# A graph layer on one core: the store of the result moved from the start to the end of SyncE's turn

## The chip, the cores and the metric
The kernel runs on one core of a Trainium2 chip. The time is the device time of one execution in microseconds (us). Five engines work side by side, each on its own list of instructions in order, and wait for one another by semaphores: TensorE (PE, matrix products), VectorE (DVE), ScalarE (ACT), GpSimd (POOL) and SyncE (SP), which here only issues DMA transfers. A core has 16 DMA engines that move the data.

## The reference
There are 50,000 nodes with 256 features each and 25,000 edges. Each edge sends a message from its two ends; the messages are averaged per source node and go, with the node's own features, through a gated recurrent update, a normalization, a residual and a second normalization.

```python
h = jnp.concatenate([x[row], x[col]], axis=-1)
msgs = jax.nn.silu(h @ W1.T + b1) @ W2.T + b2
agg = jax.ops.segment_sum(msgs, row, num_segments=n_nodes)
cnt = jax.ops.segment_sum(jnp.ones((row.shape[0], 1), x.dtype), row, num_segments=n_nodes)
agg = agg / (cnt + 1e-08)
gi = agg @ w_ih.T + b_ih
gh = x @ w_hh.T + b_hh
r = jax.nn.sigmoid(i_r + h_r)
z = jax.nn.sigmoid(i_z + h_z)
n = jnp.tanh(i_n + r * h_n)
x_new = (1.0 - z) * n + z * x
...
return gamma * (x_new - mu) / jnp.sqrt(var + 1e-05) + beta
```

The output is `_layernorm(x + <that>)`, in float32.

## The kernel before
The work has two stages. The first runs over 196 tiles of 128 edges: it gathers the rows of both ends, computes the messages (already multiplied by the input weights of the update) and stores them in the DRAM tensor `messages`. The second stage runs over 196 pairs of node blocks, a block being 128 nodes, and is the one that the change touches.

For a pair the second stage does this, by engine:
- GpSimd gathers the rows of `messages` that belong to the pair into `mg` (`gather_rows`, L347), forms `xb` = features plus beta (`add_beta`, L413) and two inverse standard deviations by a power (L420, L428).
- SyncE loads the counts (two rows of `oh`, L324), the transposed features `xts` (L329) and the features `xs` (L334), and stores the finished pair from `yy` to `out_y` (`store_y`, L338).
- TensorE sums the messages of a node by a product with a one-hot matrix (`segment_sum`) and adds the products with the hidden weights `whh`, half 0 and half 1 of the pair, all into the PSUM tiles `banks`.
- ScalarE scales the sums (`mean_scale`, L542), takes the sigmoids of both halves (`gates0`, `gates1`, L530), the tanh (L548), the squares for the second variance (`squares`, L564) and the last normalization (`last_norm`, L554). Both `squares` and `last_norm` write into `yy`; what `squares` writes there is overwritten by `last_norm`.
- VectorE does the rest: `gated_h` (writes `rhn`, L852), `n_input` (`npre`, L858), the difference with `nt`, the statistics (`st`, L916) and their aggregate (`ag`, L922), the residual `uu` and small steps between them.

The order of all this is written by hand. On each engine `node_turns` (L235) walks through turns; in turn t it runs the parts of a list one after the other, each for pair t + its lag. SyncE's list holds `store_y` with lag -7, the counts and `xts` with lag +3 and `xs` with lag +2. On ScalarE `squares` has lag -4, behind it `gates1` has lag 0 and `last_norm`, first in a turn, lag -6. On VectorE `gated_h` comes first with lag -1, and `aggregate1` near the end with lag -1. On GpSimd `add_beta` is last with lag -2. On SyncE turns 12 to 191 run as a hardware loop of four turns each, the others are written out.

Most tiles of the stage have QU = 4 buffers, indexed by pair modulo 4. So `squares` of pair q writes into the buffer of `yy` out of which pair q - 4 was stored, and waits for the landing of that store by the semaphore `n_stored` (L562). SyncE's issue of a transfer also waits: the load of `xs` for pair q + 4 waits until `xb` and the difference of pair q have been computed (L332, L333), `xts` and the counts wait for TensorE (L328, L323), the store waits for `n_y`, which `last_norm` counts up (L337). `add_beta` of pair q waits for the aggregate of pair q + 1 on VectorE.

Of the kernel before, what the change touches and what calls it, by code (L numbers as in the profile page):

```python
# [63 lines left out]
def gnn_layer(nc, x, xt, src, dst, w1t, b1, w2, b2, wiht, whht, bih, bhh, gamma, beta, consts, out):  # L64
# [4 lines left out]
    with ctx:  # L69
# [165 lines left out]
        def node_turns(eng, parts, first, last):  # L235
            def step(q, u):
                for part, lag in parts:
                    if not isinstance(q, int) or 0 <= q + lag < PAIRS:
                        part(q + lag, (u + lag) % QU)

            head = QU * (-(min(lag for _, lag in parts) // QU) + 1)
            tail = PAIRS - QU * -(-max(lag for _, lag in parts) // QU)
            for q in range(first, head):
                step(q, q % QU)
            with eng.Fori(head // QU, tail // QU) as g:
                for u in range(QU):
                    step(g * QU + u, u)
            for q in range(tail, PAIRS + last):
                step(q, q % QU)
# [13 lines left out]
        def _(sp):  # L263
# [75 lines left out]

            sp.wait_ge(cn_put, 16 * len(CHUNKS))  # L340
            sp.wait_ge(tab_ready, 1)
            node_turns(sp, ((store_y, -7), (load_counts, 3), (load_x, 3), (load_rows, 2)), first=-3, last=7)
            for s in range(QU):
                sp.wait_ge(n_stored[s], 16 * TURNS)

# [788 lines left out]
```

## Time and profile before

| | |
|---|---|
| median of 3 runs | 2368.65 us (2368.18 to 2369.07) |
| profiled execution, own time | 2368.18 us |
| its span | 2366.2 us |
| mean granted clock of TensorE | 0.991 |
| busy shares | PE 96%, DVE 84%, ACT 63%, POOL 61% |
| instructions | 46,571 |
| DMA | 521.09 MB, 220 GB/s in the mean |

The span runs from the first to the last instruction of the profiled execution. An engine's busy time counts its instructions alone, and for SyncE nothing is counted, since it only waits and issues. An engine at 96% of the span is close to being the limit by itself, but with two stages of different mix the share of each stage has to be looked at. A landing is the moment at which a transfer's semaphore is complete, counted from the start of its issue.

### The profile page before, as it was taken

How to read it: one execution, taken by the hardware profiler on the slowest of the kernel's cores; microseconds unless marked ns; L12 is line 12 of the kernel's file. 1: busy time of each engine (PE TensorE's matmuls, PEld its weight loads, DVE VectorE, ACT ScalarE, POOL GpSimd, SP SyncE). 2: the span in 40 equal slices, each digit the busy share in tenths (PEclk: the TensorE clock that was granted, in tenths of full speed). 3: DMA queues.
4: the chain of work that ended last, by engine and by line, in shares of the span. 5: the costliest groups of instructions: out<-in, count | busy, mean ns of one | idle time of the engine just before them, and what ended most of it. 6: DMA issues, size and time to landing. Idle time of an engine off the chain costs nothing.

```text
span 2366.2 us, 46571 instructions
## 1 busy us (share of the span) xinstructions
PE 2278.3 (96%) x10226; PEld 1620.5 (68%) x10226; DVE 1993.6 (84%) x6129; ACT 1500.4 (63%) x2959; POOL 1437.9 (61%) x1479
## 2 busy tenths in 40 slices
PE   6999999999999998899999999999999999999995
PEld 4888888888888886566666666666666666666663
DVE  6777777777777776599999999999999999999998
ACT  3444444444444444477777777777777777777776
POOL 5444444444444441577777777777777777777774
PEclk9999999999999999899999999999999999999998
DMA  4666666666666665666766666666666666666663
GB/s 150 232 231 230 230 231 231 231 228 230 230 229 228 230 232 201 209 222 227 227 227 226 224 229 223 225 222 222 215 223 225 225 223 220 227 219 225 224 217 112
DMA packets 192885, 521.09 MB, mean 220 GB/s; under 512 B 51393, under 2 KB 53977, under 8 KB 192857
## 3 DMA queue, kind: packets, MB, share of 16 engines
q1 hardware_dynamic: 116752, 313.91, 37.1%
q0 software_dynamic: 75264, 206.47, 27.1%
q10 hardware_dynamic: 840, 0.40, 0.1%
q8 instruction: 9, 0.15, 0.0%
q14 instruction: 20, 0.16, 0.0%
HBM read 468.80 MB, written 206.73 MB: 285 GB/s over the span
## 4 chain that ended last, share of the span: by engine, by line
PE 39%; DVE 24%; POOL 16%; issue 16%; DVEq 2%; POOLq 1%; DMA 1%; ACT 0%; SPq 0%; ACTq 0%
PE banks L938 35%; POOL rs L420 6%; POOL mg L347 5%; PE banks L950 4%; DVE zd L869 3%; DVE xn L875 3%; DVE st L916 3%; POOL rs L428 3%; DVE rhn L852 3%; DVE diff L864 3%; DVE tg L880 2%; POOL xb L413 2%; DVE uu L891 2%; DVE ag L922 2%; DVE oh L843 2%
## 5 line engine op out<-in xcount | busy, mean ns | idle before, releaser
L938 PE MATMUL banks<-whh,xts 128*128 128x512 f32 (+1 forms) x3136 | 1089.5, 485 | 0.0
L938 PEld LDWEIGHTS banks<-whh,xts 128*128 128x128 f32 x3136 | 552.2, 190 | 312.5 <-issue 281.8
L347 POOL DMA_INDIRECT mg<-messages,rows_now x392 | 467.9, 1194 | 171.2 <-issue 80.3
L347 POOL DMA_INDIRECT xsrc<-in_x,src_now x196 | 187.1, 954 | 419.3 <-PE banks L950 412.0
L413 POOL TENSOR_TENSOR xb<-xs,betab 128x512 f32<-128x512 f32 x196 | 250.6, 1279 | 198.5 <-DVE ag L922 198.5
L938 PE MATMUL banks<-mg,oh 128*128 128x512 f32 (+1 forms) x1568 | 323.6, 348 | 35.6 <-DVE npre L858 17.6
L480 ACT ACTIVATE msg<-banks 128x512 fp32r<-128x512 f32 (+1 forms) x392 | 192.6, 491 | 244.3 <-PE banks L938 217.1
L542 ACT ACTIVATE banks<-banks,rcount 128x768 f32<-128x768 f32 x392 | 326.7, 871 | 32.2 <-PE banks L938 22.5
L938 PEld LDWEIGHTS banks<-mg,oh 128*128 128x128 f32 x1568 | 253.8, 189 | 126.8 <-issue 75.0
L645 DVE TENSOR_TENSOR msg<-banks,msg 128x512 fp32r<-128x512 f32 (+1 forms) x392 | 200.0, 552 | 152.2 <-ACT msg L480 152.2
L554 ACT ACTIVATE yy<-uu,nmr,rs 128x256 f32<-128x256 f32 x392 | 214.0, 593 | 169.1 <-DVE nmr L911 169.1
L938 PE MATMUL banks<-bias_hn,ones 128*128 128x256 f32 x392 | 266.9, 681 | 0.0
L938 PE MATMUL banks<-wsh,silh 128*128 128x512 f32 (+1 forms) x784 | 264.1, 337 | 2.8 <-DVE msg L645 2.8
L938 PE MATMUL banks<-wsl,silh 128*128 128x512 f32 (+1 forms) x784 | 263.8, 337 | 0.0
L938 PE MATMUL banks<-wsh,sill 128*128 128x512 f32 (+1 forms) x784 | 263.2, 336 | 0.0
L530 ACT ACTIVATE rz<-banks 128x512 f32<-128x512 f32 x392 | 229.0, 584 | 4.8 <-PE banks L938 4.8
L347 POOL DMA_INDIRECT xdst<-in_x,dst_now x196 | 186.5, 951 | 65.1 <-issue 64.8
L548 ACT ACTIVATE nt<-npre 128x512 f32<-128x512 f32 x196 | 123.9, 632 | 155.3 <-DVE npre L858 155.3
L461 ACT ACTIVATE eh<-banks 128x512 fp32r<-128x512 f32 x196 | 117.4, 599 | 164.7 <-PE banks L950 154.5
L564 ACT ACTIVATE yy<-uu,nm 128x256 f32<-128x256 f32 x392 | 194.7, 503 | 2.5 <-DVE nm L900 2.5
L891 DVE SCALAR_TENSOR_TENSOR uu<-tg,rs,xb 128x256 f32<-128x256 f32 x392 | 173.7, 481 | 0.0
L880 DVE SCALAR_TENSOR_TENSOR tg<-xn,ag,gammab 128x256 f32<-128x256 f32 x392 | 171.2, 478 | 0.0
(128 smaller groups left out, 4151.6 us busy)
## 6 DMA issues: line engine op xcount, KB each, us to landing
messages<-msg SPq DMA_DIRECT2D x196, 772.0 KB, 3.3
xts<-in_xt SPq DMA_DIRECT2D x196, 256.0 KB, 6.7
xs<-in_x SPq DMA_DIRECT2D x196, 256.0 KB, 3.6
out_y<-yy SPq DMA_DIRECT2D x196, 256.0 KB, 3.5
mg<-messages,rows_now POOLq DMA_INDIRECT x392, 7.5
xsrc<-in_x,src_now POOLq DMA_INDIRECT x196, 3.5
xdst<-in_x,dst_now POOLq DMA_INDIRECT x196, 2.9
oh<-counts SPq DMA_DIRECT2D x196, 2.0 KB
```

Source lines behind the costliest of these rows:

```text
L347: nc.gpsimd.indirect_dma_start(out=dst_tile, out_offset=None, in_=rows, in_offset=bass.IndirectOffsetOnAxis(ap=table, axis=0), bounds_chec ...
L413: nc.gpsimd.tensor_tensor(out=xb[:, u, :], in0=xs[:, u, :], in1=betab[:, :], op=ALU.add)\
L420: nc.gpsimd.tensor_tensor(out=rs1[:, u - 1:u + 1, :].rearrange("p q h -> p (q h)"), in0=ve1[:, u - 1:u + 1, :].rearrange("p q h -> p (q h) ...
L480: nc.scalar.activation(msg[:, u % EU, n0:n1], p_g[:, part, 0:n1 - n0], ACT.Copy).then_inc(e_gh[part], 1)
L530: nc.scalar.activation(rz[:, u % 2, h, :], pn[u % 2][:, h, 0, :], ACT.Sigmoid).then_inc(S[f"n_rz{h}"], 1)
L542: nc.scalar.activation(sums_now, sums_now, ACT.Copy, scale=rcount[:, bass.ds(q * 2 + h, 1)])\
L554: last = nc.scalar.activation(yy[:, u, h * D:(h + 1) * D], uu[:, u, h * D:(h + 1) * D], ACT.Identity, bias=nmr[:, u, h:h + 1], scale=rs2[: ...
L564: last = nc.scalar.activation(yy[:, u, h * D:(h + 1) * D], uu[:, u, h * D:(h + 1) * D], ACT.Square, bias=nm2[:, u, h:h + 1], accum_out=sq2 ...
L645: nc.vector.tensor_tensor(msg[:, u % EU, HALF + n0:HALF + n1], p_g[:, part, 0:n1 - n0], msg[:, u % EU, n0:n1].bitcast(f32), ALU.subtract). ...
L880: last = nc.vector.scalar_tensor_tensor(out=tg[:, u % 2, h * D:(h + 1) * D], in0=xn[:, u, h * D:(h + 1) * D], scalar=ag1[:, u, h, 0:1], in ...
L891: last = nc.vector.scalar_tensor_tensor(out=uu[:, u, h * D:(h + 1) * D], in0=tg[:, u % 2, h * D:(h + 1) * D], scalar=rs1[:, u, h:h + 1], i ...
L938: return nc.tensor.matmul(out_, lhsT, rhs, start=start, stop=stop, skip_group_check=skip)
```

## The change
The list that `node_turns` walks on SyncE gets another order: `store_y` stands last instead of first. The lags, the first and last turn, and all the waits are the same.

```diff
             sp.wait_ge(cn_put, 16 * len(CHUNKS))
             sp.wait_ge(tab_ready, 1)
-            node_turns(sp, ((store_y, -7), (load_counts, 3), (load_x, 3), (load_rows, 2)), first=-3, last=7)
+            node_turns(sp, ((load_counts, 3), (load_x, 3), (load_rows, 2), (store_y, -7)), first=-3, last=7)
             for s in range(QU):
                 sp.wait_ge(n_stored[s], 16 * TURNS)
```

On SyncE the first turn of the hardware loop reads before, from the jump into the loop on (`oh`, `xts` and `xs` are loads, `out_y` is the result, and the names behind "waits" are the semaphores):

```order
L245 UNCONDITIONAL_BRANCH
L245 ISA
L338 ISA [waits n_y]
L338 DMA out_y<-yy 128x512
L324 ISA [waits n_sg1]
L324 DMA oh<-counts 2x256
L329 ISA [waits n_mm]
L329 DMA xts<-in_xt 128x512
L190 REGISTER_ALU
L334 ISA [waits n_xb,n_diff]
L334 DMA xs<-in_x 128x512
```

And in the changed kernel, on the same engine from the same jump on:

```order
L245 UNCONDITIONAL_BRANCH
L245 ISA
L324 ISA [waits n_sg1]
L324 DMA oh<-counts 2x256
L329 ISA [waits n_mm]
L329 DMA xts<-in_xt 128x512
L190 REGISTER_ALU
L334 ISA [waits n_xb,n_diff]
L334 DMA xs<-in_x 128x512
L337 REGISTER_ALU
L338 ISA [waits n_y]
L338 DMA out_y<-yy 128x512
```

The store of a turn now stands behind the three loads of that turn, the last of which waits for `n_xb` and `n_diff`. Around the loop's start, where the written-out turns end, the difference on SyncE is this (a leading - is a row of before alone, + of the changed kernel alone):

```order
 L329 DMA xts<-in_xt 128x512 [waits n_mm]
 L334 DMA xs<-in_x 128x512 [waits n_xb,n_diff]
+L338 DMA out_y<-yy 128x512 [waits n_y]
 L245 UNCONDITIONAL_BRANCH
 L245 ISA
-L338 ISA [waits n_y]
-L338 DMA out_y<-yy 128x512
 L324 ISA [waits n_sg1]
 L324 DMA oh<-counts 2x256
```

A load of `xs` is followed by a store in both kernels. The store behind it belonged to the next turn before, and belongs to the same turn now, so at the same place in the queue the pair that is stored is one lower. The lists of the other four engines have the same rows in both kernels.

## Rows read from the trace of the kernel before

**Rows 1.** The page's summary: busy us, share, instructions; VectorE in 40 slices.
```profile
PE 2278.3 (96%) x10226; PEld 1620.5 (68%) x10226; DVE 1993.6 (84%) x6129; ACT 1500.4 (63%) x2959; POOL 1437.9 (61%) x1479
...
DVE  6777777777777776599999999999999999999998
```

**Rows 2.** Table of stretches: from:to, length, busy of each engine, PEclk, DMA share, GB/s.
```profile
4.50:990.00 985.50, 945.90 (x5247) 774.99 (x5247) 697.66 (x2155) 461.73 (x823) 428.51 (x517) 0.99 0.61 223
900.00:1000.00 100.00, 77.11 (x339) 57.29 (x337) 57.67 (x138) 43.90 (x72) 33.44 (x34) 0.90 0.56 204
1000.00:2300.00 1300.00, 1280.73 (x4786) 812.22 (x4785) 1230.80 (x3772) 987.40 (x2026) 970.73 (x920) 1.00 0.68 223
```

**Rows 3.** DMA issues from 1000 to 2300 us: KB each, median us to landing.
```profile
xs<-in_x SPq DMA_DIRECT2D x184, 256.0 KB, 3.6
...
out_y<-yy SPq DMA_DIRECT2D x183, 256.0 KB, 3.6
```

**Rows 4.** Waits, 1000 to 2300 us: who <- for whom, us in total, times, longest.
```profile
POOL xb L413 <- DVE ag L922: 165.4, 184, 1.6
ACT yy L554 <- DVE nmr L911: 159.3, 183, 1.9
...
PE banks L938 <- DVE npre L858: 17.2, 47, 1.0
```

**Rows 5.** Waits of SyncE's queue, 1000 to 2300 us.
```profile
SPq L190 <- POOL xb L413: 887.8, 184, 5.9
```

**Rows 6.** Timeline of SyncE, two turns: start us, duration us, what.
```profile
1497.33 0.33 SPq L334 DMA_DIRECT2D xs<-in_x  x1
1498.24 0.35 SPq L338 DMA_DIRECT2D out_y<-yy  x1
...
1504.94 0.33 SPq L334 DMA_DIRECT2D xs<-in_x  x1
1505.53 0.44 SPq L338 DMA_DIRECT2D out_y<-yy  x1
1506.23 0.26 SPq L324 DMA_DIRECT2D oh<-counts  x1
...
1511.80 0.33 SPq L334 DMA_DIRECT2D xs<-in_x  x1
```

**Rows 7.** Timeline of ScalarE, same turn; in brackets idle before, and releaser.
```profile
1507.58 0.51 ACT L564 ACTIVATE yy<-uu,nm 128x256 f32<-128x256 f32 x1
...
1508.56 0.59 ACT L530 ACTIVATE rz<-banks 128x512 f32<-128x512 f32 x1
...
1511.66 0.63 ACT L548 ACTIVATE nt<-npre 128x512 f32<-128x512 f32 x1 [0.45 <-DVE npre L858]
```

**Rows 8.** Landings of `out_y`: all, 1000 to 1500, 2000 to 2300, 1505 to 1548.
```profile
DMA to landing us min/median/max: 2.0/3.5/7.8
...
DMA to landing us min/median/max: 2.7/3.6/6.6
...
DMA to landing us min/median/max: 2.6/3.7/7.8
...
DMA to landing us min/median/max: 2.9/3.2/6.7
```

**Rows 9.** Timeline of VectorE, two turns.
```profile
1502.88 0.25 DVE L922 BATCH_NORM_AGGREGATE ag<-st 128x2 f32<-128x6 f32 x2
...
1503.37 0.69 DVE L852 TENSOR_TENSOR rhn<-rz,banks 128x512 f32<-128x512 f32 x1
...
1510.05 0.25 DVE L922 BATCH_NORM_AGGREGATE ag<-st 128x2 f32<-128x6 f32 x2
1510.21 0.69 DVE L852 TENSOR_TENSOR rhn<-rz,banks 128x512 f32<-128x512 f32 x1
1510.94 0.69 DVE L858 TENSOR_TENSOR npre<-rhn,banks 128x512 f32<-128x512 f32 x1
```

**Rows 10.** Timeline of GpSimd, the `xb` of this turn.
```profile
1503.42 1.28 POOL L413 TENSOR_TENSOR xb<-xs,betab 128x512 f32<-128x512 f32 x1 [1.56 <-DVE ag L922]
```

## The prediction, made before the changed kernel ran

> **What bounds the kernel now.** I read the summary of the page first, then a table of the stages, then the waits of the last stage, then two turns of that stage instruction by instruction. The summary [rows 1] shows TensorE (PE) busy 96% of the span and VectorE 84%; the slices show that these are two stages with different mixes. The table of stretches [rows 2] puts numbers on them: up to 990 us VectorE is busy 71% and from 1000 us on 95%, with PE at 98.5% and the granted clock at 1.00. The change touches only the second stage, the 196 pair turns of the node update. From 1000 to 2300 us SyncE issued 184 row loads [rows 3], so a turn takes 1300 / 184 = 7.07 us; PE and VectorE both fill nearly all of it, so a new wait of even some tenths of a microsecond has nowhere to go.
>
> The waits of that stretch [rows 4] show short, spread idle times: ScalarE (ACT) and GpSimd (POOL) wait for VectorE 159 and 165 us in sum, PE waits for `npre` 17 us. No row has a store of the result as the releaser. SyncE's own wait is one thing only: 888 us for `xb` of GpSimd [rows 5]. It is idle most of each turn, in front of the row load.
>
> Now two turns closely. In SyncE's queue [rows 6] the order is row load (1504.94), store (1505.53), counts (1506.23), `xts` right behind, then nothing until the next row load at 1511.80. By the lags in the code the store at 1505.53 is that of pair 70, in turn 77; pair 69 was stored at 1498.24. ScalarE [rows 7] runs the squares of pair 73 at 1507.58; they write into `yy[73 % 4]`, the buffer of pair 69, so they must wait until the store of 69 has landed. The median landing is 3.5 us after the issue [rows 8], so that was 1498.24 + 3.5 = 1501.7: 5.8 us early. This slack is what the change spends.
>
> **The change part by part.** One part of SyncE's turn is put behind three others; nothing is added or removed and the other engines' instructions stay as they are. Before, turn 77 began with the store of 70. Now the store of 69 ends turn 76, the store of 70 ends turn 77. In the queue the cycle of kinds is row load, store, counts, `xts` both times, only the pair index in the store goes down by one. Two consequences.
>
> (a) The loads gain nothing. In the steady state counts and `xts` still come behind one store, at the same distance from the row load. One turn in four the store came 0.91 us behind the row load, over the loop's jump (1497.33 to 1498.24), and 0.59 us in the others [rows 6]; now the store is ahead of the jump. I count that 0.3 us as nothing: it falls on one store in four, and at best takes 0.3 us from a wait.
>
> (b) Each store is issued one whole turn later. The store of 69 takes the place at 1505.53 and lands 3.5 us later, at 1509.0; the squares want the buffer at 1507.58. ScalarE stands 1.4 us in nearly every turn. Queued behind the squares are the second sigmoid of pair 77 (`rz`, 1508.56, ends 1509.15), the last norm and the tanh [rows 7]; VectorE's `rhn` of pair 77 at 1510.21 waits for that sigmoid [rows 9]. It has only 1510.21 - 1509.15 = 1.06 us of slack, so the median wait already comes out of it by about 0.4 us, and PE's segment sum of pair 79 stands behind `npre`, right behind `rhn`.
>
> The delay is not paid once: it closes a loop. The store's place in the queue is behind the row load, which waits for `xb`, which waits for the aggregate `ag` on VectorE. So, from `rhn` to `rhn`:
> - `rhn` 1503.37 to the aggregate 1510.05 on a full VectorE: 6.68 us [rows 9];
> - aggregate 1502.88 to `xb` 1503.42, whose end releases the row load 1504.94, to the store 1505.53: 2.65 us [rows 6, 9, 10];
> - landing: L;
> - start of squares 1507.58 to the end of the sigmoid 1509.15: 1.57 us [rows 7];
> - two semaphore handovers, 0.06 us each by what lies between the start of ScalarE's tanh 1511.66 and the end of `npre` at 1511.63 (0.03) and a little more for a landing: 0.1 us together.
>
> That is 11.0 us + L, and it spans two turns: the aggregate 1502.88 stands just ahead of the `rhn` of 76, and the sigmoid it delays belongs to 77, whose aggregate closes the loop. Stores of odd and even pairs form two such chains, and every turn has to keep behind both. With L = 3.5 a turn is 14.5 / 2 = 7.25 us, above 7.07: the loop becomes the bound, ahead of PE and VectorE.
>
> L is the disputed number. The landings range from 2.0 to 7.8 us, with medians of 3.5 over all stores and 3.6 and 3.7 over two stretches [rows 8]; in the seven stores from 1505 to 1548 the median is 3.2 and the longest 6.7. A long landing pushes the chain in full, while a short one wins back only what the 7.07 us of the other engines allow, so the value that counts is above the median. Against it, a longer turn loads the queues less than the present 0.68 [rows 2]. I take L = 3.9 (estimate: between the medians and the long end, near the medians): (11.0 + 3.9) / 2 = 7.45 us, 0.38 us more than now. It holds from the first squares that need a store (pair 4) to the end of the loads, some 190 turns: 0.38 x 190 = 72 us. Lower end: L = 3.2, 7.1 us, +6 us. Upper end: L = 5.2, the middle between the largest median, 3.7, and the 6.7 us of the longest of the seven, 8.1 us, +196 us. I stand nearer to the median row.
>
> The profiled execution took 2368.18 us around its span of 2366.2, the median of three runs 2368.65; the turns before the stage and the last stores are as they were. 2368.65 + 72 = 2441, I say 2442 us.
>
> What is late next is the sigmoid, then `rhn`, then PE. ScalarE's own work cannot take over as the bound: 987 us in 184 turns [rows 2] are 5.4 us a turn.
>
> **The rivals.**
> - *The store lands in time* (no slowdown). If the landing that the squares feel is short, the loop is slack. It decides at 11.0 + L = 2 x 7.07, L = 3.1 us; below that, all that remains is inside the 1.06 us of slack, and the time is 2368 to 2372 us. For it: the median of the seven stores from 1505 us is 3.2 and the shortest of them 2.9. Against: the median over all stores is 3.5, and over two long stretches of this stage 3.6 and 3.7 [rows 8]. A rule speaks for it: the Trainium skill's "DMA: Bandwidth & Descriptors", "Anatomy of one DMA", gives a transfer about 2.0 us plus its bytes over 436 GB/s, which for the 256 KB of `out_y` is an estimate of 2.6 us. By that rule the loop would be 13.6 / 2 = 6.8 us, under the present turn, and the change would cost nothing. The trace does not agree, with 3.5 us for this transfer beside the loads and gathers.
> - *The landing grows* (much slower). If the late store meets the gathers worse than now, L = 5.2 and above: from 2565 us. Against: the store keeps its place behind the row load in the queue.
> - *The clock falls.* ScalarE's wait makes PE pause 0.4 us a turn. Between 900 and 1000 us, where PE was busy 77%, the granted clock was 0.90 [rows 2]; at that share the turn's PE work of about 6.9 us would stretch by 0.7 us, +130 us, 2500 us. Against: here PE would still be busy 93% (6.96 of 7.45 us), in short pauses.
> - *The loads come earlier* (faster). The waits show at most PE's 17 us for `npre` and no wait for `xts` or counts: 2352 us. It would need a turn in which the store's issue held the loads up; the order in the queue after the row load is unchanged, so nothing supports it.
> - *The change does nothing*, because the wait for `n_stored` is met by another order. Same time as the first; the lags of the code say otherwise.
>
> **How the numbers follow.** My forecast (loop with L from 3.2 to 4.4) 0.78; store in time or nothing done 0.05; long landings 0.08; clock 0.04; a small slowdown at L just over 3.1 0.03; faster 0.02. The range for 8 in 10 is 2393 (L = 3.4, a turn of 7.2 us, +25) to 2498 (L = 4.5, 7.75 us, +0.68 x 190 = +129). A difference of 0.2%, 5 us, is about what a measurement can tell here. Slower by more 0.93, within 0.05, faster 0.02.
>
> **What would show it.** In the changed trace: the turn grows to about 7.45 us; the squares of `yy` on ScalarE get an idle time before them that ends with `out_y`, 1 to 2 us in nearly every turn; `rhn` on VectorE waits for the sigmoid; PE waits for `npre` a few tenths a turn; the order of SyncE's issues in a turn looks the same. Wrong if the squares start without a wait, if the wait is there and the turn stays at 7.07 us, or if the turn lengthens while the sum 11.0 + L does not come to two turns.

## The result and the profile after

The changed kernel takes 2475.95 us in the median of four runs (2466.35 to 2481.56), the kernel before 2368.86 us: a ratio of 1.0447 with a 95% interval of 1.0414 to 1.048, 107 us slower. The prediction was 2442 us with a range of 2393 to 2498 us: the direction and the range hold, the forecast value is 34 us too low. The profiled execution took 2475.45 us, with a span of 2473.7.

The summary of the page after, and VectorE and the clock in 40 slices:

```profile
PE 2303.0 (93%) x10226; PEld 1636.9 (66%) x10226; DVE 1994.9 (81%) x6129; ACT 1503.2 (61%) x2959; POOL 1420.2 (57%) x1479
...
DVE  6777777777777764988888888888898988988888
...
PEclk9999999999999998999999999999999999999998
```

VectorE has the same work as in [rows 1] (1993.6 us) but is spread over a longer span; PE has 25 us more. The table of stretches says where (columns as in [rows 2]: length, busy of PE, weight load, VectorE, ScalarE and GpSimd, clock, DMA share, GB/s):

```profile
4.50:990.00 985.50, 946.41 (x5245) 775.46 (x5246) 697.45 (x2155) 461.74 (x823) 429.70 (x517) 0.99 0.61 223
1000.00:2300.00 1300.00, 1208.15 (x4430) 767.65 (x4429) 1139.63 (x3490) 915.60 (x1874) 880.61 (x851) 0.98 0.63 207
```

The edge stage is as before. In the node stage the same 1300 us now hold 170 loads of `xs` instead of the 184 of [rows 3], so a turn takes 7.65 us and not 7.07; 190 turns of 0.58 us more are 110 us. PE is busy 1208.15 / 170 = 7.11 us a turn against 6.96, at a granted clock of 0.98 against 1.00. The waits of that stretch (who <- for whom: us in total, times, longest):

```profile
POOL xb L413 <- DVE ag L922: 262.5, 170, 4.6
ACT yy L564 <- DMA out_y<-yy: 188.4, 116, 5.5
...
DVE rhn L852 <- ACT rz L530: 77.0, 51, 4.6
...
PE banks L938 <- DVE npre L858: 56.1, 48, 4.5
PE banks L938 <- issue: 34.8, 14, 3.5
```

The second line is new: before the change no wait of this stretch ended with `out_y`. The chain goes on in the lines below it, the sigmoid for `rhn`, `npre` for PE, as the prediction named it. But the waits are not even. 116 of 170 squares wait, 1.6 us in the mean and up to 5.5 us, and the rest do not wait at all. One of the long ones, in the timelines of SyncE, ScalarE, VectorE and PE (start, duration, what, in brackets the idle time before):

```profile
1416.90 0.69 DVE L852 TENSOR_TENSOR rhn<-rz,banks 128x512 f32<-128x512 f32 x1 [0.36 <-issue]
...
1423.59 0.25 DVE L922 BATCH_NORM_AGGREGATE ag<-st 128x2 f32<-128x6 f32 x2
...
1424.10 0.69 DVE L852 TENSOR_TENSOR rhn<-rz,banks 128x512 f32<-128x512 f32 x1
...
1425.65 0.33 SPq L334 DMA_DIRECT2D xs<-in_x  x1
1426.25 0.57 SPq L338 DMA_DIRECT2D out_y<-yy  x1
...
1432.97 0.51 ACT L564 ACTIVATE yy<-uu,nm 128x256 f32<-128x256 f32 x1 [4.58 <-DMA out_y<-yy]
...
1433.97 0.57 ACT L530 ACTIVATE rz<-banks 128x512 f32<-128x512 f32 x1
...
1434.64 0.69 DVE L852 TENSOR_TENSOR rhn<-rz,banks 128x512 f32<-128x512 f32 x1 [3.55 <-issue]
...
1436.20 2.20 PE L938 MATMUL banks<-mg,oh 128*128 128x512 f32 x8 [3.52 <-issue]
```

The store is issued at 1426.25 and the squares start at 1432.97, 6.7 us later; `rhn` follows 0.67 us behind the start of the sigmoid, and from `rhn` to `rhn` this turn takes 10.5 us. The loop of the prediction can be read off these rows: `rhn` 1416.90 to the aggregate 1423.59, 6.69 us; to the store, 2.66; to the squares, 6.72, which is the landing and one handover; to `rhn` 1434.64, 1.67. That is 17.7 us over two turns, and 11.0 without the 6.72. PE stands 3.5 us, and then this happens:

```profile
1425.00:1432.00 7.00, 6.92 (x27) 4.34 (x26) 5.84 (x19) 2.79 (x4) 6.02 (x6) 1.00 0.70 242
1432.00:1437.00 5.00, 1.48 (x9) 0.99 (x8) 2.32 (x8) 3.47 (x9) 3.35 (x5) 1.00 0.79 253
1437.00:1440.40 3.40, 3.40 (x9) 2.01 (x8) 3.33 (x9) 2.94 (x7) 0.11 (x1) 0.51 0.54 214
```

(the same table as above, of three short stretches). Behind five microseconds in which PE worked 1.48 us, the clock is 0.51 for 3.4 us, its lower level of 1.2 GHz. A mean of 0.98 over 1300 us at levels of 1 and 0.5 means about 52 us at the lower one; this is an estimate, and the rounding of 0.98 alone leaves room for 39 to 65 us.

### The profile page after: what moved, and what is told of

It reads as the page before. It is cut to its first block, busy times and chain, and to the rows that moved or that the text cites. A ratio compares the mean times of both kernels' runs of the same rounds, so it can differ in the third digit from the quotient of the medians.

```text
span 2473.7 us, 46616 instructions
## 1 busy us (share of the span) xinstructions
PE 2303.0 (93%) x10226; PEld 1636.9 (66%) x10226; DVE 1994.9 (81%) x6129; ACT 1503.2 (61%) x2959; POOL 1420.2 (57%) x1479
## 4 chain that ended last, share of the span: by engine, by line
PE 43%; DVE 21%; issue 12%; DMA 10%; POOL 9%; ACT 2%; DVEq 2%; SPq 1%; POOLq 1%; ACTq 0%
PE banks L938 39%; DMA out_y<-yy 9%; PE banks L950 3%; POOL xb L413 3%; DVE zd L869 3%; DVE xn L875 2%; DVE rhn L852 2%; DVE st L916 2%; DVE diff L864 2%; POOL mg L347 2%; DVE tg L880 2%; POOL rs L420 2%; DVE uu L891 2%; DVE oh L843 2%; DVE ag L922 1%
## 5 line engine op out<-in xcount | busy, mean ns | idle before, releaser
L938 PE MATMUL banks<-whh,xts 128*128 128x512 f32 (+1 forms) x3136 | 1105.8, 491 | 0.0
L938 PEld LDWEIGHTS banks<-whh,xts 128*128 128x128 f32 x3136 | 558.3, 192 | 320.7 <-issue 289.9
L347 POOL DMA_INDIRECT mg<-messages,rows_now x392 | 448.3, 1144 | 170.9 <-POOL rows_now L392 77.3
L938 PE MATMUL banks<-mg,oh 128*128 128x512 f32 (+1 forms) x1568 | 336.4, 358 | 118.3 <-DVE npre L858 66.9
L938 PEld LDWEIGHTS banks<-mg,oh 128*128 128x128 f32 x1568 | 263.3, 194 | 207.6 <-issue 153.1
L852 DVE TENSOR_TENSOR rhn<-rz,banks 128x512 f32<-128x512 f32 x196 | 134.9, 688 | 132.9 <-ACT rz L530 81.9
```

What stands on the lines that cost most here:

```text
L347: nc.gpsimd.indirect_dma_start(out=dst_tile, out_offset=None, in_=rows, in_offset=bass.IndirectOffsetOnAxis(ap=table, axis=0), bounds_chec ...
L852: nc.vector.tensor_tensor(rhn[:, u % 2, :, :], rz[:, u % 2, :, 0:D], pn[u % 2][:, :, 1, D:2 * D], ALU.mult)\
L938: return nc.tensor.matmul(out_, lhsT, rhs, start=start, stop=stop, skip_group_check=skip)
```

## The experiments

All are compared with the kernel before, run beside them. Each edit is against the changed kernel unless it says otherwise.

**e1, the same place with the lag of before.**

```diff
-node_turns(sp, (..., (load_rows, 2), (store_y, -7)), first=-3, last=7)
+node_turns(sp, (..., (load_rows, 2), (store_y, -6)), first=-3, last=7)
```

> The changed order, but the store with lag -6 instead of -7: at each place in SyncE's queue the same pair is stored as before the change. Theory (only the turn by which each store is later counts, through the wait of the squares for n_stored): back to 2369 us, within 5. Rival (the place of the store inside the turn, or at the loop's jump, costs by itself): stays near 2476 us or in between, above 2380.

Measured: 2368.67 us, ratio 0.9998 (0.9988 to 1.0008).

**e2, the order of before with a store one pair later** (against before).

```diff
-node_turns(sp, ((store_y, -7), (load_counts, 3), (load_x, 3), (load_rows, 2)), first=-3, last=7)
+node_turns(sp, ((store_y, -8), (load_counts, 3), (load_x, 3), (load_rows, 2)), first=-3, last=8)
```

> The order of before, but the store with lag -8: it is first in its turn and one pair later. Theory: the same as the changed kernel, 2466 to 2482 us. Rival (place in the list): 2369 us.

Measured: 2471.6 us, ratio 1.0426 (1.0409 to 1.0444); its interval meets that of the changed kernel. Both together show that the move is the same as a lag that is one larger, and that the place of the store at the loop's jump costs nothing that can be measured. The landings of e2 from 1000 to 2300 us:

```profile
DMA to landing us min/median/max: 2.3/3.2/7.6
```

The trace of the changed kernel gives no such line. e2 has the same order of stores and nearly the same time, so its row stands for it: a median of 3.2 us and a long end up to 7.6.

**e3, the store between the loads of `xts` and `xs`.**

```diff
-node_turns(sp, (..., (load_x, 3), (load_rows, 2), (store_y, -7)), ...)
+node_turns(sp, (..., (load_x, 3), (store_y, -7), (load_rows, 2)), ...)
```

> The store with lag -7 between the load of xts and the load of xs, so in front of the load that waits for xb and not behind it. Theory (the delay comes from the wait of the xs load, some 5 us of SyncE's turn): the store is about 1.2 us later than before, the 5.8 us of slack cover it, 2369 us within 5. Rival (any move behind the loads costs, through the transfer of xts ahead of it in the queue): a landing longer by xts's time, above 2380 us.

Measured: 2369.53 us, ratio 1.0004 (0.9994 to 1.0014). The time is what the theory expected, though the rival is right in one thing: the landing grows behind `xts`. These are the landings and the wait of the squares, 1000 to 2300 us:

```profile
DMA to landing us min/median/max: 4.8/7.0/9.6
...
  ACT yy L564: 8.9, 15
```

The landing takes 7.0 us instead of 3.6 [rows 3], and the store is issued later by its place as well: the 5.8 us of slack are nearly used up, and 15 squares wait. In the time of the whole kernel this costs nothing. So what hurts in the changed kernel is not a landing that grew but the wait for `xb` in front of the store.

**e4, the squares write elsewhere.**

```diff
+        sqs = sb("sqs", [P, 2, 2 * D])
...
-                need(act, n_stored[u], 16 * nth(q, u))
                 for h in range(2):
-                    last = nc.scalar.activation(yy[:, u, h * D:(h + 1) * D], uu[...], ACT.Square,
+                    last = nc.scalar.activation(sqs[:, u % 2, h * D:(h + 1) * D], uu[...], ACT.Square,
```

> The changed order, but the squares write into a tile of their own, sqs, so they no longer wait for the landing of the store; the last norm still does. Nothing of the result changes. Theory (the whole of the 107 us goes through the wait of the squares, the lower granted clock with it): 2369 us within 6, no idle time before the squares, granted clock 0.99. Rival 1 (the store behind the xs load slows other transfers): some of the 107 us stays, above 2400 us. Rival 2 (the last norm takes the wait over, since it needs the same landing): it comes about 9 us later than the squares of its pair, so only landings over 12 us could; no idle time before it.

Measured: 2368.44 us, ratio 0.9998 (0.9988 to 1.0008), clock 0.99. The stores are as late as in the changed kernel, and the whole loss is gone: everything goes through this one wait, the lower clock with it.

**e5 and e6, the squares behind the second sigmoid** (e5 on the changed kernel, e6 on before).

```diff
-node_turns(act, (..., (mean_scale, 1), (squares, -4), (gates1, 0)), first=-1, last=7)
+node_turns(act, (..., (mean_scale, 1), (gates1, 0), (squares, -4)), first=-1, last=7)
```

> The changed order on SyncE, and on ScalarE the squares behind the second sigmoid instead of ahead of it. Theory (the stall costs because the sigmoid, and behind it rhn on VectorE, stand behind the waiting squares): the squares still wait, rhn no longer waits for rz; what stands behind them now is the last norm and the tanh, with about 1.3 us more slack, so only landings above 4.4 us count: 2395 to 2425 us. Rival (a ScalarE that stands still costs, whatever is queued behind it): near 2476 us.

> The control of e5: SyncE's order as before the change, ScalarE's squares behind the second sigmoid. Both theories: 2369 us within 10, since neither squares nor sigmoid is late there; what it differs by is taken off e5.

Measured: e5 2400.74 us, ratio 1.0132 (1.0115 to 1.0149); e6 2368.4 us, 1.0001 (0.9991 to 1.0011), so the new place of the squares changes nothing by itself. Of the 107 us, 75 went because the sigmoid stood behind the waiting squares. The squares still wait in e5, 96.4 us in 70 cases, and 32 us remain:

```profile
ACT yy L564 <- DMA out_y<-yy: 96.4, 70, 4.5
...
DVE ve L905 <- ACT yy L564: 21.4, 23, 2.9
```

A wait is priced by what stands behind it. The second line is what is late now: VectorE waits in 23 turns for the squares' own result.

**e7, a quarter of the store.** Three quarters of the output are left out.

```diff
-sp.dma_start(out_pairs[bass.ds(q * P, P), :], yy[:, u, :]).then_inc(n_stored[u], 16)
+sp.dma_start(out_pairs[bass.ds(q * P, P), 0:D // 2], yy[:, u, 0:D // 2]).then_inc(n_stored[u], 16)
```

> The changed kernel, but the store writes only the first 128 of 512 columns of yy, so three quarters of the output are left out. Theory (loop of 11.0 us + landing over two turns, own bytes a part of the landing): 64 instead of 256 KB shorten each landing by some 0.4 to 1 us and relieve the queues: 2385 to 2430 us. Rival (the landing is made of the transfers ahead of it and a fixed part): 2450 us and above.

Measured: 2390.39 us (2382.63 to 2402.45), ratio 1.0092 (1.0063 to 1.0122). The landings, and how long `rhn` waits for the sigmoid, from 1000 to 2300 us:

```profile
DMA to landing us min/median/max: 2.1/2.5/5.7
...
DVE rhn L852 <- ACT rz L530: 17.6, 13, 2.5
```

The median of 2.5 us is below the 3.1 us at which the prediction let the loop come into play, and yet 21 us stay. 120 squares wait, 90 us together, but `rhn` waits for the sigmoid only 13 times, for 17.6 us: most of the squares' waits fit into the slack behind them, and a few long ones do not. The long end makes the loss.

**e8, the store late but ahead of the `xs` load.** The store itself waits for `n_xb` and is issued where the load was.

```diff
             def store_y(q, u):
+                need_apart(sp, sp_passed, S["n_xb"], min(q + 6, PAIRS) if isinstance(q, int) else q + 6)
                 sp.wait_ge(S["n_y"], q + 1)
...
-node_turns(sp, (..., (load_x, 3), (load_rows, 2), (store_y, -7)), ...)
+node_turns(sp, (..., (load_x, 3), (store_y, -7), (load_rows, 2)), ...)
```

> The changed kernel, but the store waits for n_xb itself and is issued ahead of the xs load and not behind it: the same turn, the same releaser, 0.6 us earlier and with no 256 KB load directly in front of it. Theory (only place plus landing count): 0.6 us less by the place, and if the load in front is part of the landing, up to 0.6 us less again: 2410 to 2450 us. Rival (the landing's long end comes from GpSimd's gathers, which are issued at the same moment): only the 0.6 us, 2440 us and above.

Measured: 2377.04 us, ratio 1.0036 (1.0025 to 1.0048), well below what either side expected. Landings and waits from 1000 to 2300 us:

```profile
DMA to landing us min/median/max: 2.0/2.4/5.1
...
ACT yy L565 <- DMA out_y<-yy: 29.4, 36, 2.4
...
DVE rhn L853 <- ACT rz L531: 6.7, 8, 1.5
```

The median landing is 1.2 us shorter than with the load in front [rows 3], not the 0.6 I allowed, and the longest of the stretch is 5.1 us, against 7.8 before the change [rows 8] and 7.6 in e2. The loop's sum, with the store 0.6 us earlier by its place, is then 10.4 + 2.4 = 12.8 us over two turns, 6.4 a turn, far below 7.07; of the 8 us that remain 6.7 are the eight waits of `rhn` for the sigmoid, again the long end. The rival, that the long end comes from the gathers alone, falls: with the gathers where they were, it shrinks when the load of 256 KB is no longer directly in front. Counted store by store in the same stretch, a tenth of the landings are above 5.6 us in e2 and above 3.4 us in e8.

**e9 and e10, GpSimd's gathers behind its two powers** (e9 on the changed kernel, e10 on before).

```diff
-node_turns(pool, ((gather_rows, 4), (inv_std1, -2), (inv_std2, -5), (add_beta, -2)), first=-4, last=5)
+node_turns(pool, ((inv_std1, -2), (inv_std2, -5), (gather_rows, 4), (add_beta, -2)), first=-4, last=5)
```

> The changed kernel with GpSimd's gathers behind its two powers instead of ahead of them, so that they are no longer issued within 1 us of the store but some 2 us later. Theory (besides the xs load in front, the gathers issued at the same moment make the long end of the landings, above all for every second store): the waits of the squares shrink: 2385 to 2450 us. Rival (the gathers only shift, their data meets the next store instead): 2465 us and above.

> The control of e9: SyncE's order as before the change, GpSimd's gathers behind its two powers. With landings covered by slack, the store plays no part; the powers come earlier, so that the 17 us that VectorE waits for them go: 2360 to 2370 us. The landings of out_y in this trace show what the place of the gathers does to them, against 3.5 us median and 7.8 us longest before.

Measured: e9 2443.16 us, ratio 1.0314 (1.0297 to 1.0331); e10 2358.79 us, ratio 0.9955 (0.9941 to 0.997). e10 is 9 us faster than the kernel before. In e9 the landings are even; they, the wait of the squares and the stage's row of the table:

```profile
DMA to landing us min/median/max: 3.0/3.9/5.2
...
ACT yy L564 <- DMA out_y<-yy: 221.8, 155, 3.1
...
1000.00:2300.00 1300.00, 1220.89 (x4531) 768.67 (x4531) 1165.88 (x3569) 933.00 (x1916) 863.51 (x871) 1.00 0.65 211
```

So both the load in front and the gathers beside it feed the long end: moving either takes the value that a tenth of the landings exceed from 5.6 us in e2 to 3.4 (e8) or 4.6 us (e9). The load is not needed for a single long landing, though: e11 below, with the store ahead of it as in e8, still has one of 6.7 us. The median landing is longer than in e2 (3.9 against 3.2) and the squares wait more in sum than in the changed kernel, 221.8 against 188.4 us in the same stretch, but nearly evenly, and never above 3.1 us; the clock is 1.00. This is the case that the prediction had worked out: (11.0 + 3.9) / 2 = 7.45 us a turn. The stretch holds 174 loads of `xs`, 7.47 us a turn. Yet the kernel is 33 us faster than the changed one. The loop in e9, read off one case:

```profile
1508.21 0.69 DVE L852 TENSOR_TENSOR rhn<-rz,banks 128x512 f32<-128x512 f32 x1 [0.55 <-issue]
...
1514.74 0.25 DVE L922 BATCH_NORM_AGGREGATE ag<-st 128x2 f32<-128x6 f32 x2
...
1517.21 0.35 SPq L338 DMA_DIRECT2D out_y<-yy  x1
...
1521.96 0.51 ACT L564 ACTIVATE yy<-uu,nm 128x256 f32<-128x256 f32 x1 [2.52 <-DMA out_y<-yy]
...
1523.63 0.69 DVE L852 TENSOR_TENSOR rhn<-rz,banks 128x512 f32<-128x512 f32 x1 [1.65 <-ACT rz L530]
```

The parts are 6.53, 2.47, 4.75 and 1.67 us. With 0.1 us of handover in the third, the fixed part is 10.8 us here and not 11.0, which with 3.9 would give 7.35 us a turn. So the mechanism is the one predicted, and a part of the agreement to 0.02 us is luck: the fixed part was a little too large for e9, and its longer landings, up to 5.2 us, make up for it.

**e11, e8 and e5 together.**

> e8 and e5 together: the store late but ahead of the xs load, and the squares behind the second sigmoid. Theory (the loop's sum decides: 0.6 us less by the place, 1.1 us less by the landing, about 1.3 us more slack): the loop is slack in nearly every turn, 2369 us within 4, though the squares may still wait for out_y now and then. Rival (each wait for out_y costs what it lasts): a few microseconds more, as far as the waits add up.

Measured: 2370.77 us, ratio 1.0011 (1.0001 to 1.002). The landings from 1000 to 2300 us:

```profile
DMA to landing us min/median/max: 2.0/2.5/6.7
```

The squares wait 10 times for 12.9 us, and 2 to 3 us remain of it in the time, at the edge of what can be told from nothing.

## Why the prediction held, and where it was off

- *Part (a), the loads gain nothing.* Right: e1 and e4 end at 2369 us, neither above nor below before.
- *Part (b), each store a turn later, and the squares the first to feel it.* Right, shown from both sides by e1 and e2, and e4 shows that no other way carries any of the loss.
- *The chain behind the squares.* Right by e5: with the sigmoid out of it, 75 of 107 us go.
- *The loop and its sum of 11.0 us + L over two turns.* The loop closes in the rows of the changed kernel (11.0 + 6.7 = 17.7 us for two turns) and of e9. With even landings the sum comes out: 7.45 worked out, 7.47 measured in e9, where the closeness is in part luck, as said there.
- *L = 3.9 as the one landing that counts.* This is the step that failed. The measured turn of 7.65 us asks for (2 x 7.65) - 11.0 = 4.3 us, if the clock's part is counted in it. I had written that the value that counts is above the median, and still took one value near the medians for a quantity whose long end does the harm: a landing of 6.7 us makes a turn of 10.5 us, while a landing below 3.1 us gives nothing back, because PE and VectorE need their 7.07 us anyway. The forecast of 1 to 2 us of waiting "in nearly every turn" missed for the same reason: 54 of 170 squares do not wait, and the others wait up to 5.5 us. e7 and e8 show it, as their median landings alone (2.5 and 2.4 us) would cost nothing and they lose 21 and 8 us. e2 shows it as well: with its median of 3.2 us the sum is 14.2 us over two turns, 7.1 us a turn, which the prediction prices at 6 us, and 103 us were measured. With that median the prediction's last sign of being wrong, a longer turn to which 11.0 + L does not come, is met: 14.2 against 15.3 us. That the time fell into the range is thus in part luck in the choice of L.
- *The rival in which the clock falls.* I gave it 4 in 100 as an event by itself, with short pauses of 0.4 us in PE as the argument against. The pauses are not short where the landing is long, 3.5 us in the turn shown, and the clock did fall behind them, to half, for about 52 us in sum. It is not a rival but a part of the case that came true, and a term that the forecast's sum left out. PE's busy time grew by 25 us over the whole span (2303.0 against 2278.3), which bounds its share from above. Not all of it need be the clock's: in e9, at a granted clock of 1.00, PE's busy time is 12 us above that of before as well:

```profile
PE 2290.7 (94%) x10226; PEld 1621.8 (66%) x10226; DVE 1995.1 (82%) x6129; ACT 1499.1 (61%) x2959; POOL 1379.5 (56%) x1479
```

No run separates the clock from the long landings that bring it about: e9 removes both at once, and is 33 us faster, of which some 9 us may be the gain that its control e10 shows without any late store; that leaves about 24 us for the two together.
- *The rival of the page's rule.* By the Trainium skill's "DMA: Bandwidth & Descriptors", "Anatomy of one DMA", about 2.0 us plus the bytes over 436 GB/s, the store would land in an estimated 2.6 us; the section fits this to transfers issued from GpSimd, and SyncE issues the store. Where the store is not issued directly behind a load the trace comes near it, 2.4 us in e8; behind the `xs` load it is 3.6 and behind `xts` 7.0 us. What stood in front of the transfer counted at least as much as its bytes: without the load in front the median fell from 3.6 to 2.4 us, and with a quarter of the bytes to 2.5 us (e7).

## What to carry to other kernels

A part that moves behind a part with a long wait becomes later by that wait, even if the order of the instructions on the queue looks the same: compare which index stands at each place. For a buffer that is reused after a DMA, work out the slack against the longest landings and not the median, since late ones are paid in full and early ones are not paid back. And let what must not be late stand ahead of the waiting instruction on its engine, or give the waiting instruction a buffer of its own: the squares did not need `yy`, and with their own tile the late store cost nothing.

## What the runs showed of the hardware that I had not expected

- The landing of the same 256 KB store took 2.4 us in the median ahead of the `xs` load (e8), 3.6 behind it [rows 3] and 7.0 behind the `xts` load (e3), all from SyncE's queue; a quarter of the bytes behind `xs` took 2.5 us.
- The place of GpSimd's gathers changes the spread of the store's landings more than their middle. With the gathers behind the powers the median was 3.9 us and the longest 5.2 (e9) and 5.6 (e10), against a median of 3.6 and up to 7.8 before [rows 3, 8].
- A pause of PE of 3.5 us was followed by 3.4 us at a granted clock of 0.51. In e9, with more waiting of the squares in sum but none above 3.1 us, the stage kept 1.00.
- With the gathers behind the powers the kernel before gained 9 us, though PE had seemed full. Its waits for `npre` fell from 17.2 us [rows 4] to 12.2 us, and this wait of VectorE for the power, in the kernel before, is gone (first line e10, second line before, both from 1000 to 2300 us):

```profile
PE banks L938 <- DVE npre L858: 12.2, 45, 0.9
...
DVE nmr L911 <- POOL rs L428: 17.3, 90, 1.1
```

How the 9 us divide between the two, no run shows.
